# A gated attention and state-space block on one core: outputs in token order, the skip term on GpSimd, the zero-token test from ScalarE sums, batch 2 loaded earlier, the last store in halves

**Trace summary.** The page is one execution under the profiler, slowest core; times in us unless marked ns, Lnnn a source line. Parts: engine busy times, 40 slices in busy tenths (PEclk is TensorE's granted clock), DMA queues, the critical chain, the costliest instruction groups (busy, mean ns, idle before and its releaser), DMA issues.

```text
span 265.2 us, 5136 instructions
## 1 busy us (share of the span) xinstructions
PE 242.2 (91%) x1854; PEld 228.4 (86%) x1854; DVE 201.6 (76%) x430; ACT 169.1 (64%) x314; POOL 106.0 (40%) x178
## 2 busy tenths in 40 slices
PE   2879989577899999999999999999999999898894
PEld 1668888556699999999999999999999999798793
DVE  0688958897879968996899679967996799667331
ACT  1256537451597668776877687768777757573571
POOL 5776480566313740464046414641464404311000
PEclk9999999959999999999999999999999999999999
DMA  7988295323422032222422142213300200010101
GB/s 208 402 296 313 43 315 157 104 50 83 117 51 67 20 103 68 64 58 67 110 43 72 58 117 44 71 44 121 86 1 8 75 0 1 2 40 2 41 2 40
DMA packets 21979, 23.65 MB, mean 89 GB/s; under 512 B 12657, under 2 KB 17266, under 8 KB 21570
## 3 DMA queue, kind: packets, MB, share of 16 engines
q1 hardware_dynamic: 20992, 22.34, 28.4%
q10 hardware_dynamic: 962, 0.98, 1.4%
HBM read 18.30 MB, written 4.72 MB: 87 GB/s over the span
## 4 chain that ended last, share of the span: by engine, by line
PE 65%; DVE 11%; ACT 7%; DMA 5%; SPq 5%; POOL 4%; issue 3%; ACTq 0%; DVEq 0%
PE ps L924 12%; PE ps L925 12%; PE ps L926 12%; PE ps L1050 6%; PE ps L1008 5%; DMA xT<-in_xT 3%; PE ps L1021 3%; PE ps L1063 3%; SPq L365 2%; PE ps L1072 2%; PE ps L1080 2%; DMA const<-in_const 2%; PE ps L1128 2%; PE ps L1006 1%; PE ps L941 1%
## 5 line engine op out<-in xcount | busy, mean ns | idle before, releaser
L924 PE MATMUL ps<-gl_h,w_h 128*128 128x256 f32 x128 | 38.5, 300 | 0.7 <-DVE gl_l L1475 0.7
L924 PE MATMUL ps<-m_h,w_h 128*128 128x256 f32 x128 | 37.0, 289 | 0.0
L741 ACT ACTIVATE late<-ps,small 128x256 f32<-128x256 f32 x64 | 26.9, 473 | 14.9 <-PE ps L926 14.9
L926 PE MATMUL ps<-gl_h,w_l 128*128 128x256 f32 x128 | 36.2, 283 | 0.0
L925 PE MATMUL ps<-gl_l,w_h 128*128 128x256 f32 x128 | 36.1, 282 | 0.0
L926 PE MATMUL ps<-m_h,w_l 128*128 128x256 f32 x128 | 35.7, 279 | 0.0
L925 PE MATMUL ps<-m_l,w_h 128*128 128x256 f32 x128 | 35.7, 279 | 0.0
L503 POOL TENSOR_TENSOR soft<-soft,srec 128x640 f32<-128x640 f32 x16 | 21.7, 1356 | 18.9 <-DVE srec L1404 18.9
L1475 DVE TENSOR_TENSOR gl_l<-late,gl_h 128x512 fp32r<-128x512 f32 x32 | 22.5, 706 | 6.2 <-ACT gl_h L744 6.1
L924 PEld LDWEIGHTS ps<-gl_h,w_h 128*128 128x128 f32 x128 | 24.4, 190 | 1.9 <-issue 1.1
L925 PEld LDWEIGHTS ps<-gl_l,w_h 128*128 128x128 f32 x128 | 24.4, 191 | 0.1
(11 more groups left out here) (206 smaller groups left out, 712.8 us busy)
## 6 DMA issues: line engine op xcount, KB each, us to landing
adj<-in_adj SPq DMA_DIRECT2D x8, 440.0 KB, 3.6
vo<-label_values SPq DMA_DIRECT2D x8, 320.0 KB
xT<-in_xT SPq DMA_DIRECT2D x8, 256.0 KB, 2.8
late<-in_wmod SPq DMA_DIRECT2D x1, 2048.0 KB, 9.2
x<-in_x SPq DMA_DIRECT2D x8, 256.0 KB, 3.6
stage<-in_w SPq DMA_DIRECT2D x2, 1024.0 KB, 6.3
out<-res SPq DMA_DIRECT2D x8, 256.0 KB, 3.3
vo_rows<-vo SPq DMA_DIRECT2D x32, 56.0 KB, 2.0
```

The source lines that it names most:

```text
L741: act.activation(gl[:, k], bank((PROB, B7)[q % 2], 2, N)[:, k % 2], ACT.Gelu_apprx_tanh, bias=b12[:, k:k + 1]).then_inc(gelu_s, 1)
L924: pe.matmul(out, wh, xh, start=first, stop=False, skip_group_check=True)
L926: return pe.matmul(out, wl, xh, start=False, stop=last, skip_group_check=True)
```

**Starting point.**

| | before |
|---|---|
| time, median of 3 | 270.61 us (268.66 to 270.73) |
| the profiled execution's own time | 267.07 us |
| its span | 265.2 us |
| TensorE (PE) busy | 242.2 us, 91% |
| VectorE (DVE) busy | 201.6 us, 76% |
| ScalarE (ACT) busy | 169.1 us, 64% |
| GpSimd (POOL) busy | 106.0 us, 40% |
| chain that ended last, by engine | PE 65%, DVE 11%, ACT 7%, DMA 5%, SPq 5%, POOL 4%, issue 3% |

**Reference program.**

```python
row_zero = v.sum(-1) == 0                     # tokens whose features sum to zero
q_exp = where(row_zero[..., None], 0, q[:, None])
self_feat = concat([v, q_exp], -1) @ W_self.T + b_self
y = v + relu(self_feat + attention(d=0) + attention(d=1))

u = ln(y) * (1 + scale_a) + shift_a
y = y + gate_a * (2 * (scan(u @ B_bar.T) @ C.T).real + D_diag * u)
m = (ln(y) * (1 + scale_c) + shift_c) * (1 + scale_ff) + shift_ff
out = y + gate_ff * (gelu(m @ W1 + b1) @ W2 + b2)
```

**Change tried.**

- `rowsums` goes. ScalarE sums each token's features while copying x (`token_sums`), VectorE compares the sums with zero, and four DMAs per batch carry the flags from a column into two rows of `nz`.
- `s5_out` and `mlp_down` swap the roles of their operands, so that the results come out with tokens on the partitions. `s5_transposes`, `mlp_transposes`, `gated`, `mlp_output` and ScalarE's `keep_y2` go.
- The gates now lie along the free axis. They are computed once, transposed, stored to DRAM, and each batch loads its 5 x 256 gate values broadcast over 128 partitions (`load_gates`). GpSimd scales the S5 output weights with them (`gated_weights`), forms the skip term plus y (`skip_term`, `skip_sum`), and adds the bias term to the kept residual (`keep_y2`). VectorE gates the MLP output (`gate_output`) and adds.
- Batch 2 of xT, and the adjacency of batch 2, are loaded ahead of w2. x has two buffers.
- The result of the last batch is computed and stored in two halves.
- Prologue, turn and epilogue are ordered anew on every engine. The cuts leave out the new prologue and epilogue order, and constants and buffers.

```diff
+            def nonzero_row(u):
+
+                sp.wait_ge(nz_slots, 1)
+                sp.wait_ge(nzc_ready, u + 1)
+                for row in (u, 32 + u):
+                    for t in range(NT):
+                        sp.dma_start(f32(nz[row:row + 1, u, t * P:(t + 1) * P]), nzc[:, u % 2, t:t + 1])\
+                            .then_inc(nz_ready[u % 2], 16)
...
+            def load_gates(u):
+                if u == 0:
+                    sp.wait_ge(gates_stored, 16)
+                if u >= 3:
+                    sp.wait_ge(kept_s, u - 2)
+                    sp.wait_ge(ffg_ready, NT * (u - 2))
+                sp.dma_start(grow[:, u % 3].rearrange("p j f -> p (j f)"),
+                             dram["gates"][u:u + 1].broadcast_to([P, NJ * F])).then_inc(grow_loaded[u % 3], 16)
...
             copies_of_values(0)
             sp.wait_ge(kbd_cleared, 1)
             sp.wait_ge(kh_copied, D * KT)
             key_blocks(1)
             value_rows(0)
+            load_xT(2)
             sp.wait_ge(kh_ready, D)
             sp.wait_ge(low["wq"], 1)
             load("w1")
+            copies_of_values(1)
+            value_rows(1)
+            nonzero_row(1)
+            load_adj(2)
...
-            load_xT(2)
-            value_rows(1)
-            load_adj(2)
-            load_x(1)
+            load_gates(0)
+            load_gates(1)
+            load_gates(2)
...
                 key_blocks(i + 3)
                 copies_of_values(i + 3)
                 load_xT(i + 4)
                 value_rows(i + 3)
                 load_adj(i + 4)
-                load_x(i + 3)
+                nonzero_row(i + 3)
+                load_x(i + 4)
                 store(i)
+                load_gates(i + 3)
             key_blocks(B - 1)
...
+            def gated_weights(u):
+
+                waited(pool, c_ready, u)
+                pool.wait_ge(grow_loaded[u % 3], 16 * (u // 3 + 1))
+                if u == 0:
+                    pool.wait_ge(cw_ready, 1)
+                pool.tensor_tensor(cwg[:], cw[:], grow[:, u % 3, 0], ALU.mult).then_inc(cwg_ready, 1)
+
+            def keep_y2(u):
+
+                pool.wait_ge(y2_ready, u + 1)
+                pool.wait_ge(res_ready, GIVEN + u)
+                pool.wait_ge(grow_loaded[u % 3], 16 * (u // 3 + 1))
+                pool.tensor_tensor(y2_kept[:], y2[:], grow[:, u % 3, 2].unsqueeze(1).broadcast_to([P, NT, F]),
+                                   ALU.add).then_inc(kept_s, 1)
 
             def skip_term(u):
 
-                pool.wait_ge(u_ready, KT * u + KT)
-                pool.tensor_tensor(gdu[:], uT[:], cur_a[:, 6:6 + KT].unsqueeze(2).broadcast_to([P, KT, N]), ALU.mult)\
-                    .then_inc(gdu_ready, 1)
+                for t in range(NT):
+                    pool.wait_ge(ln_s[0], NT * u + t + 1)
+                waited(pool, y2_ready, u)
+                pool.wait_ge(mod_ready, 1)
+                pool.wait_ge(grow_loaded[u % 3], 16 * (u // 3 + 1))
+                row = lambda j: grow[:, u % 3, j].unsqueeze(1).broadcast_to([P, NT, F])
+                pool.tensor_tensor(skip[:], ln[:, 0], row(3), ALU.mult).then_inc(skip_step, 1)
+                pool.wait_ge(skip_step, 2 * u + 1)
+                pool.tensor_tensor(skip[:], skip[:], row(4), ALU.add).then_inc(skip_step, 1)
+
+            def skip_sum(u):
+
+                pool.wait_ge(skip_step, 2 * u + 2)
+                pool.wait_ge(y_ready, u + 1)
+                pool.tensor_tensor(skip[:], skip[:], y[:], ALU.add).then_inc(skip_ready, 1)
...
             def turn(un, ua, ub, uc):
                 take_mlp_params(ub)
                 label_weights(ua)
+                rstd_of(ub, 0)
                 take_s5_params(ub)
-                rstd_of(ub, 0)
+                skip_term(ub)
+                value_blocks(ua)
                 x_parts(un)
-                value_blocks(ua)
-                take_gate(uc)
-                skip_term(ub)
+                gated_weights(ub)
+                keep_y2(uc)
+                skip_sum(ub)
...
+            def token_sums(u):
+
+                act.wait_ge(s_x[u % 2], 16 * (u // 2 + 1))
+                waited(act, nzc_ready, u - 1)
+                waited(act, x_summed, NT * u)
+                for t in range(NT):
+                    act.activation(summed_x[:, t], x[:, u % 2, t], ACT.Copy, accum_out=xsum[:, u % 2, t:t + 1])\
+                        .then_inc(x_summed, 1)
...
             def turn(un, ua, ub, uc):
                 gelus(uc, 0)
                 features_high(ua)
-                keep_y2(uc)
+                load_gelu_table(ub)
                 s5_input(ub)
                 features_full(ua)
+                gelus(uc, 1)
+                token_sums(un)
+                additive(ua)
                 queries(ua, 0)
-                gelus(uc, 1)
                 queries(ua, 1)
-                additive(ua)
                 gelus(uc, 2)
...
                 transposed(ua, 1)
-                mlp_output(uc)
-                load_gelu_table(ub)
+                label_float(un)
                 mlp_input(ub)
-                label_float(un)
...
             def s5_out(u):
-                if u == 0:
-                    pe.wait_ge(cw_ready, 1)
+                pe.wait_ge(cwg_ready, u + 1)
                 pe.wait_ge(cz_s, u + 1)
-                for f in range(KT):
-                    last = pe.matmul(bank(B6, KT, N)[:, f], cw[:, f * P:(f + 1) * P], cz, start=True, stop=True)
+                for t in range(NT):
+                    last = pe.matmul(bank(B6, NT, F)[:, t], cz[:, t * P:(t + 1) * P], cwg[:], start=True, stop=True)
...
-                for f in range(KT):
-                    cols = slice(f * P, (f + 1) * P)
+                for t in range(NT):
+                    rows_t = slice(t * P, (t + 1) * P)
                     for k in (2 * q, 2 * q + 1):
-                        last = three(ps[:, SCORE + f, 0:N], w2_h[:, k, cols], w2_l[:, k, cols], gl_h[:, k],
-                                     gl_l[:, k], k == 0, k == FT - 1)
+                        last = three(ps[:, SCORE + t, 0:F], gl_h[:, k, rows_t], gl_l[:, k, rows_t], w2_h[:, k],
+                                     w2_l[:, k], k == 0, k == FT - 1)
...
             def turn(un, ua, ub, uc):
-                rowsums(ua)
                 mlp_up(uc, 0)
                 features(ua)
                 condition_part(ua)
                 mlp_up(uc, 1)
                 ln_transposes(ub, 0)
+                additive(ua)
                 queries(ua, 0)
                 s5_in(ub)
                 queries(ua, 1)
-                additive(ua)
                 mlp_up(uc, 2)
                 scores(ua, 0)
                 scores(ua, 1)
                 mlp_up(uc, 3)
+                mlp_down(uc, 0, ua)
                 s5_out(ub)
-                mlp_down(uc, 0, ua)
                 mlp_down(uc, 1, ua)
-                s5_transposes(ub)
                 prob_transposes(ua, 0)
                 mlp_down(uc, 2, ua)
                 prob_transposes(ua, 1)
                 mlp_down(uc, 3, ua)
+                ln_transposes(ub, 1)
                 own_features(ua)
-                ln_transposes(ub, 1)
...
             def nonzero(u):
 
-                dve.wait_ge(row_sums, u + 1)
-                dve.tensor_scalar(nz[0:64], ps[0:64, sums_bank(u), 0:N], 0.0, const[0:64, bass.ds(u + C_BSEL, 1)],
-                                  ALU.not_equal, ALU.mult).then_inc(nz_ready, 1)
+                dve.wait_ge(x_summed, NT * (u + 1))
+                if u >= 2:
+                    dve.wait_ge(nz_ready[u % 2], 32 * NT * (u // 2))
+                dve.tensor_scalar(nzc[:, u % 2], xsum[:, u % 2], 0.0, None, ALU.not_equal).then_inc(nzc_ready, 1)
...
+            def s5_residual(u):
                 dve.wait_ge(c_ready, u + 1)
...
-                dve.wait_ge(at_ready, u + 1)
-                waited(dve, y2_copied, u)
-                dve.tensor_tensor(y2[:], bank(B6, NT, F), y[:], ALU.add).then_inc(y2_ready, 1)
+                dve.wait_ge(skip_ready, u + 1)
...
+            def gate_output(u):
+                dve.wait_ge(kept_s, u + 1)
+                for t in range(NT):
+                    dve.wait_ge(ff_ready, NT * u + t + 1)
+                    dve.tensor_tensor(ffg[:, t], ps[:, SCORE + t, 0:F], grow[:, u % 3, 1], ALU.mult)\
+                        .then_inc(ffg_ready, 1)
+
             def result(u):
-                dve.wait_ge(fft_ready, u + 1)
                 dve.wait_ge(s_out, 16 * (GIVEN + u))
-                dve.tensor_tensor(res[:], bank(B7, NT, F), y2_kept[:], ALU.add).then_inc(res_ready, 1)
+                dve.wait_ge(ffg_ready, NT * (u + 1))
+                dve.tensor_tensor(res[:], ffg[:], y2_kept[:], ALU.add).then_inc(res_ready, 1)
+
+            def last_result(t):
+                u = B - 1
+                dve.wait_ge(kept_s, u + 1)
+                dve.wait_ge(s_out, 16 * (GIVEN + u))
+                dve.wait_ge(ff_ready, NT * u + t + 1)
 ```

(174 more changed lines are left out.)

378 lines of the change are left out of this document (174 added, 204 removed).

**Outcome.** New time over old: 1.0183, so slower.

| | before | after |
|---|---|---|
| time, median of 9 | 268.76 us (267.03 to 270.73) | 273.83 us (272.02 to 274.83) |
| the profiled execution: time, span | 267.07, 265.2 us | 273.64, 271.9 us |
| TensorE (PE) busy, matmuls | 242.2 us, 1854 | 240.0 us, 1759 |
| VectorE busy | 201.6 us | 216.1 us |
| ScalarE busy | 169.1 us | 164.7 us |

The kernel became slower: the ratio is 1.0183, interval 1.015 to 1.0217. Every ratio here compares the fast executions of both kernels alone, so it can differ a little from the ratio of the medians. Where the 6.7 us of span went is seen by cutting both traces at the same places: the start of VectorE's first residual (`y<-ps,x`) of batch 2 and of batch 6. Windows of the kernel before: stretch, length, then busy us (instructions) of PE, PEld, DVE, ACT and POOL, granted TensorE clock, DMA share, GB/s.

What follows compares the result with a forecast made beforehand. It took TensorE to bound the kernel where the change acts most, through a chain of waits from turn to turn. Gains of 8.2 + 1.5 + 1 + 1 less 2.5 gave 9.2 us, so 261.4 us, between 254 and 269.

Steps and rivals of the forecast that it cites:

- six turns shorter by 1.37 us each: Full turns: TensorE loses the sums over ones and two groups of transposes, 1.37 us per turn, 8.2 us over six batches.
- 1.5 us at the end: End: two half-size VectorE steps and half a store replace gating, transposes, VectorE's sum and the full store; some 1.5 us less.
- 1 us in batch 7's S5 chain: Batch 7's S5 chain, partly bare, loses its gating and its transposes: 1 us won.
- 1 us won in the prologue: Prologue: batch 2's earlier load and the new order win some of TensorE's 6.5 us idle between 50 and 79 us: 1 us.
- 2.5 us given back by late flags and a later normalization: Turns: flags arrive by DMA shortly before their matmul, and label biases precede the normalization TensorE transposes; 2.5 us lost.
- GpSimd stays off the path: Turns: GpSimd gets about four more 512-element passes each, but with 17 us free in 28 does not delay the kernel.
- The other side: Turns: late flags or the S5 chain over VectorE and GpSimd make each 1.2 us longer; 275 us; slower by over 1%: 0.09.

**Why the prediction was wrong.**

It forecast 261.4 us as a sum of five terms: six turns shorter by 1.37 us each, 1.5 us at the end, 1 us in batch 7's S5 chain, 1 us won in the prologue, and 2.5 us given back by late flags and a later normalization. The sum starts from 270.61 us, the median of three runs. The time came out at 273.83 us, against 268.76 before in nine runs.

**The prologue: forecast 1 us won, measured 9.95 us lost.** This is the step that failed and decides the sign. From 7 us to the residual of batch 2 TensorE had, in the two profiled executions, 11.89 us idle before and 17.49 after, and half-clock time went from 6.8 to 17.0 us.

**The main cause of the slowdown: the flags' way by DMA.** With every flag DMA and its wait taken out (the zero-token term is then missing from the result), the kernel took 269.15 us, ratio 1.0039 (0.9987 to 1.0091) to the kernel before instead of 1.0183 (1.015 to 1.0217), and the span fell from 271.9 to 267.1 us. So the flags made the kernel slower than before; that it did not become faster has the further causes below. Of the 9.95 us lost in the prologue, 4.61 went with the flags' DMAs in the profiled executions. The zero test used to be made by TensorE itself, from ones. Now four DMAs of 0.5 KB stand between VectorE and the condition matmul. Those of batch 0 are issued behind a 2 MB load and took 8.7 us to land; in the profiled execution TensorE waited 2.9 us for them, and the work behind ran at half clock, 0.22 us from one matmul to the next instead of 0.12. With batch 0's flags alone taken out, TensorE waited 2.85 us at batch 1, whose flags were issued late, and the kernel took 272.52 us. The prediction named the late flags, but put them in the turns, inside a lump of 2.5 us. In the turns they cost nothing that shows: four turns take 104.50 us with them and 104.46 without. Its prologue term held no price for the flags, and none for the clock.

**Waiting or clock.** The mean granted clock was 0.968 in nine executions with the flag DMAs and 0.973 in nine without. By an estimate from these clocks and spans, 2 x (1 - clock) x span, the time at half clock fell from 17.4 to 14.3 us; that is worth at most some 1.5 of the 4.3 us by which the mean span fell. By this estimate the rest is waiting. The Trainium skill, "TensorE: Matmul & The Clock Gate", section "HAM oscillation — how this bites in real kernels", describes a kernel whose waits for DMA between its matmuls bring the array back to its half clock time after time. Here the 6.8 us at 0.50 right behind the 2.9 us wait agree; the 2.85 us wait at batch 1, with the clock at 1.00 behind it, brought no such fall. The stretch from 43.9 us has only 0.38 us of waiting right ahead of it, so the waits of this trace do not explain every stretch. A second execution of the same prologue, 99.90 us long against 99.75, waited 0.4 us at most for batch 0's flags and ran at half clock elsewhere. Where in a given execution the clock falls stays open.

**What is left in the prologue, 5.3 us, is only partly read.** It is all TensorE idle time in the two traces, mostly for batch 1's probabilities and the S5 chain of batch 0. In the trace of the kernel without flag DMAs GpSimd takes up batch 1's probabilities at 59.99 us, 3.3 us after their sums are ready at 56.73, behind the skip term, a low part, the skip sum and the weight scaling, and before the skip term, at 54.08 us, it has waited 2.2 us for the gates. Taking the skip term's three passes out cut TensorE's wait for the probabilities from 3.8 to 1.2 us in batch 1, yet that kernel took 277.43 us; giving batch 1 its old order, with no flag DMA, took 278.81 us. How the 5.3 us divide into passes, gates and order stays open.

**"GpSimd stays off the path": failed as a step.** The prediction counted 17 us free in 28, and neither the order nor the neighbour. GpSimd holds the probabilities of the softmax, so what stands ahead of them in its program can delay TensorE. And its passes slow VectorE: with the skip term's passes, single scans took up to 1.81 us; without them, all eight took 0.69. VectorE's busy time rose by 14.5 us, to 216.1, where the prediction had it level; without these passes it was 211.8 us, so some 4 us of it went with them, and the rest is not taken apart. The Trainium skill, "GPSIMD Engine Reference", section "8. Key points", says that the two share their ways to SBUF and collide where VectorE reads two SBUF inputs; the scan, with two, agrees.

**The turns: forecast 1.37 us each, measured 0.55.** The forecast had six of them, 8.2 us; the four full turns won 2.20 us together. The removed instructions were sized rightly. But TensorE was no longer alone in bounding the turn: it idles 0.87 us in the four turns where it had idled 0.00, and from start to start, with the gaps ahead of them, the scores cost 0.40 us more per turn and the transposes of the probabilities 0.28. Moving ScalarE's token sums behind the exponentials removed the wait at the scores, and the one at the probabilities grew: the turn stayed at 26.1 us. This suggests that the chain from the scores over VectorE's softmax to GpSimd's probabilities is now as long as TensorE's work; no run shortened that chain to show it.

**The end: forecast 2.5 us, measured about 1.1 to 1.6.** The stretch from batch 6's residual to the end lost 1.05 us, that from batch 7's 1.6. The halves paid: from the MLP's last matmul to the end it is 3.3 us instead of 4.4, so 1.1 us, against 1.5 us forecast as won. Batch 7's S5 chain, forecast to win 1 us, gave nothing: from its residual to the sum that ends its S5 part it took 13.95 us before and 14.06 after. Its scan took 1.80 us beside GpSimd's skip sum, 0.69 before, and TensorE waited 1.80 us for what follows from it. The first half of the last result also waited for batch 6's store, which reads the only result buffer, until 268.04 us; as the last matmul ended only at 268.62 us and the second half began at 268.85, that can have cost some 0.2 us at most.

**The other side** was named at 275 us, near the measured time, with a chance of 0.09, but on another ground: turns 1.2 us longer. The turns were shorter and the prologue longer, so it is luck that its figure came near.

**What to carry to other kernels.**

A computed value that made a detour by DMA cost a wait here where its DMAs were issued behind a large load, and where they were issued late: in a prologue, price such a detour by what stands ahead of it in the issuing engine's order. If TensorE's clock falls behind the wait, the work there costs more too, so look at the granted clock; but take the clock's share from many executions and not from one pair of traces. Before work is given to an engine "with free time", look at what stands behind it in that engine's order, and at who works beside it. Read the prologue, the turn and the end as three terms: here 2.2 us won in the turns and 1.05 us in the rest were paid for by 9.95 us in the prologue.

**What the runs showed of the hardware.**

- Small DMAs issued right behind a large one landed late: 0.5 KB took 8.3 to 8.7 us behind a 2 MB load in the medians of three traces, 2.4 us in the median over the whole kernel.
- VectorE's instructions with two inputs stretch beside a GpSimd pass: the scan from 0.69 to 1.81 us, and, with the skip term's passes taken out, a 0.30 us instruction to 1.34 us because another GpSimd pass had moved beside it. With less work on GpSimd that kernel was slower (277.43 us). In the full turns the low parts of the gelu tell the same; the first row is the kernel before, the second after, the third the kernel without the skip term's passes, all from 106 to 212 us (busy us, mean ns | idle us):

```profile
L1475 DVE TENSOR_TENSOR gl_l<-late,gl_h 128x512 fp32r<-128x512 f32 x17 | 11.4, 669 | 0.1
```

```profile
L1520 DVE TENSOR_TENSOR gl_l<-late,gl_h 128x512 fp32r<-128x512 f32 x16 | 14.5, 909 | 0.0
```

```profile
L1492 DVE TENSOR_TENSOR gl_l<-late,gl_h 128x512 fp32r<-128x512 f32 x16 | 10.7, 667 | 0.0
```

- A wait of 2 to 3 us for DMA may or may not bring TensorE to half clock: a wait of 2.90 us was followed by 6.8 us at half clock and, without the skip term's passes, one of 2.07 us by 3.4 us, which began 2 us behind it; behind waits of 2.85 and 2.49 us the clock stayed at 1.00.
- One program, executed twice, can take the same time on different grounds: of two executions of the same prologue, 99.75 and 99.90 us long, TensorE was idle for 17.49 us of one and for 21.37 us of the other.
